# The engine that makes the low parts of the expert weights in the prologue

### What is the reference?

```python
h = patches @ W.T + b + pos                      # 128 x 196 tokens x 192
h = h + mamba_block(layernorm(h))                # in_proj, conv, scan, gate, out_proj
f = layernorm(h)
g = einsum('bsh,ehi->ebsi', f, routed_gate)      # 192 x 384 for each expert
u = einsum('bsh,ehi->ebsi', f, routed_up)
out_e = einsum('ebsi,eih->ebsh', silu(g) * u, routed_down)
h = h + shared_expert(f) + einsum('ebsh,bse->bsh', out_e, combine_w)
```

### What was edited?

The subtraction that makes a piece's low part is taken out of GpSimd's program and put into VectorE's, at the same places in the list of steps. GpSimd's own wait for the subtraction it has just done goes with it.

```diff
@@ block.gpsimd
-            def piece(n):
-
-                hi, lo, rows, _ = pieces[n]
-                pool.wait_ge(piece_hi, n + 1)
-                gp.tensor_tensor(lo, piece_raw[n % len(piece_raw)][rows, :], hi[rows], ALU.subtract).then_inc(piece_lo, 1)
-                pool.wait_ge(piece_lo, n + 1)
-
...
-            for n in range(PIECES):
-                steps[f"piece{n}"] = lambda g, n=n: piece(n)
@@ block.vector
+            def piece(n):
+
+                hi, lo, rows, _ = pieces[n]
+                dve.wait_ge(piece_hi, n + 1)
+                V.tensor_tensor(lo, piece_raw[n % len(piece_raw)][rows, :], hi[rows], ALU.subtract).then_inc(piece_lo, 1)
...
+            for n in range(PIECES):
+                steps[f"piece{n}"] = lambda g, n=n: piece(n)
```

### Where does the old version spend its time?

How to read it: one execution, slowest core, us unless ns; L and a number is a source line. 1 busy time by engine, 2 the same in 40 slices (tenths; PEclk the granted TensorE clock), 3 DMA queues, 4 the chain that set the end, 5 groups by cost and what they waited for, 6 DMA issues and landing times. The chain is left out here.

```text
span 572.9 us, 12621 instructions; the slowest of 8 cores (568.9 to 574.0 us)
## 1 busy us (share of the span) xinstructions
PE 508.2 (89%) x4437; PEld 362.2 (63%) x4437; DVE 492.0 (86%) x1249; ACT 358.6 (63%) x909; POOL 314.9 (55%) x348
## 2 busy tenths in 40 slices
PE   1967587799899999999999999999999998999985
PEld 1945354755668566866667666856686666665654
DVE  3779989779799999999999999989999999977553
ACT  2157387458664975777585966587558758655421
POOL 8557355413863585538734874376634655483422
PEclk9959669869999999999999999999999999999989
DMA  8645020000001200030002100120000000000100
GB/s 233 228 137 132 11 86 0 23 1 2 2 1 36 93 1 2 6 122 2 2 1 69 60 1 2 43 87 1 2 25 20 3 2 21 23 3 0 37 8 24
DMA packets 9734, 22.20 MB, mean 39 GB/s; under 512 B 1382, under 2 KB 4582, under 8 KB 9672
## 3 DMA queue, kind: packets, MB, share of 16 engines
q1 hardware_dynamic: 9672, 21.41, 12.4%
HBM read 16.59 MB, written 2.41 MB: 33 GB/s over the span
## 5 line engine op out<-in xcount | busy, mean ns | idle before, releaser
L572 POOL TENSOR_TENSOR resth_lo<-fh,resth_hi 128x8 f16<-128x8 f32 x96 | 29.4, 307 | 118.1 <-ACT fh_hi L771 118.0
L574 POOL TENSOR_TENSOR fh_lo<-fh,fh_hi 128x384 f16<-128x384 f32 x96 | 89.0, 927 | 0.0
L1010 DVE SCALAR_TENSOR_TENSOR conv<-xpad,cols,conv 128x392 f32<-128x392 f32 x96 | 84.7, 884 | 2.3
L763 ACT ACTIVATE ft<-gate 128x392 f32<-128x392 f32 x96 | 47.3, 493 | 54.8 <-PE gate L1544 53.1
L1562 PE MATMUL down<-down_hi,fh_hi 128*128 128x192 f16 x288 | 71.6, 248 | 10.2 <-DVE acc L1237 9.5
L1214 DVE SCALAR_TENSOR_TENSOR ft<-ft,gate 128x392 f32<-128x392 f32 x96 | 53.5, 557 | 24.0 <-ACT ft L763 23.6
L1564 PE MATMUL down<-down_hi,fh_lo 128*128 128x192 f16 x288 | 71.1, 247 | 0.0
L1563 PE MATMUL down<-down_lo,fh_hi 128*128 128x192 f16 x288 | 71.1, 247 | 0.0
L1223 DVE TENSOR_TENSOR fh<-ft,up 128x392 f32<-128x392 f32 x96 | 52.6, 548 | 0.5
L1320 PE MATMUL mix<-tok_hi,pat_hi 128*98 128x192 f16 x192 | 37.9, 261 | 14.6 <-ACT pat_hi L600 11.9
L771 ACT ACTIVATE fh_hi<-fh 128x384 f16<-128x384 f32 x96 | 49.4, 515 | 0.0
(11 more groups left out here) (298 smaller groups left out, 1785.3 us busy)
## 6 DMA issues: line engine op xcount, KB each, us to landing
patches<-in_patches SPq DMA_DIRECT2D x16, 588.0 KB, 6.4
out<-acc SPq DMA_DIRECT2D x8, 288.0 KB, 2.2
ft<-in_experts_gate SPq DMA_DIRECT2D x2, 384.0 KB, 3.6
fh<-in_experts_up SPq DMA_DIRECT2D x2, 384.0 KB, 3.7
acc<-h SPq DMA_DIRECT2D x8, 73.5 KB
conv<-in_tok_w SPq DMA_DIRECT2D x1, 576.0 KB, 3.8
y<-in_out_weights SPq DMA_DIRECT2D x1, 576.0 KB, 13.1
zb<-in_w SPq DMA_DIRECT2D x1, 547.0 KB, 10.1
```

What stands on the lines that cost most here:

```text
L574: gp.tensor_tensor(fh_lo[:, e % 2, k, :], fh[:, (t - 1) % 2, 0:MAIN], fh_hi[:, e % 2, k, :], ALU.subtract).then_inc(flo_ready.sem, 1)
L763: A(ft[:, t % 2, :], gate_ps[t % 2][:, 0:T], ACT.Tanh, scale=0.5).then_inc(ft_ready.sem, 1)
L1010: ins = V.scalar_tensor_tensor(out, xpad[:, k, :, tap:tap + TOKENS], col["conv_w"][:, TAPS * k + tap:TAPS * k + tap + 1], out, ALU.mult, A ...
```

### How fast was the old version?

| what | value |
|---|---|
| time, median of 3 runs | 575.24 us (574.97 to 576.43) |
| profiled execution: its own time | 575.95 us |
| its span, slowest core | 574.0 us (all cores 568.9 to 574.0) |
| TensorE matmul busy, page | 508.2 us, 89% |
| VectorE busy | 492.0 us, 86% |
| ScalarE busy | 358.6 us, 63% |
| GpSimd busy | 314.9 us, 55% |
| VectorE busy in 30:40, 40:50, 50:60, 60:70 us | 7.38, 9.76, 9.86, 8.85 us of 10 |
| TensorE busy in the same four stretches | 4.78, 9.21, 5.81, 4.26 us of 10 |

### Faster or slower?

New time over old: 1.0074, so slower.

The changed kernel takes 579.76 us (579.43 to 579.97, 4 runs) against 575.26 us (574.97 to 576.43, 4 runs): 4.5 us slower by the medians. The ratio over all runs is 1.0074, with a 95% interval of 1.006 to 1.0088. The page's first lines for the kernel after show that the sums hardly moved: VectorE has 491.2 us where it had 492.0, although 11 subtractions were added to it, and GpSimd has 22.6 us less than its 314.9.

The account below looks back on a forecast made before the run. Group 0's chain through VectorE was taken to set the pace. About 11 us of subtractions less 8 us of stalls left 3 us, overlapping the waits to 4 to 5 us late: 575.2 + 4.3 = 579.5 us, range 575.5 to 583.5.

Parts of the forecast that it names:

- VectorE's chain of group 0 sets the pace between 21 and 67 us, and GpSimd is not on the path: Where the change acts, group 0's chain through VectorE was to set the pace, busy nearly without a gap from 40 us.
- A subtraction costs 0.95 to 1.0 us on VectorE, 11 us in all: Work added to VectorE: 11 subtractions of 768 columns at 0.95 to 1.0 us each, about 11 us.
- About 8 us of stalls go, so 3 us stay against the change: VectorE's stalls behind GpSimd end, putting about 8 us back; the balance is 3 us against the change.
- Pieces 3 and 4 hold the output weights and `xa_lo` back by 4 us: VectorE waits for high parts ending at 33.51 and 35.11, so xa_lo starts about 4 us later than at 35.53.
- Piece 8 holds back the first taps: Its high part ended at 47.88 us and moves with xa_lo, so the convolution taps cannot start at 46.66.
- 4 to 5 us late at 70 us, and most of it reaches the end: Waits and balance overlap in group 0's chain; full pipeline work follows, so the kernel ends 4.3 us later.
- The way to the other side: Larger stalls end, waits fall where VectorE would have stalled, later stages absorb the rest: 573.5 us; chance of faster 0.11.

### Why was the prediction right?

The main cause is the order on VectorE. Each of its subtractions waits for a high part that ScalarE makes, and what stands behind it in VectorE's program, the chain of group 0, waits with it. In the changed kernel VectorE stands 6.9 us for high parts. With these waits alone put into the kernel before, no work moved, it took 583.17 us, 7.6 us more than the kernel before beside it (575.54). With five of the 11 subtractions moved behind steps where their high parts are done, the changed kernel took 576.38 us, and 3.7 of the 4.5 us of loss were back.

Point by point, with "the stretch" for the time from VectorE's first operation on TensorE's bias products (30 us) to the second group's normalization (68 us before, 72.5 after):

- *VectorE's chain of group 0 sets the pace between 21 and 67 us, and GpSimd is not on the path.* Right from 30 us on: the stretch grew by 4.44 us and the kernel by 4.50. Not before that: VectorE idles 2.8 us there for the bias products in either kernel, and it starts on them at 29.3 to 30.5 us before and 29.3 to 30.1 after, depending on the core. The first three subtractions cost nothing that the trace shows.
- *A subtraction costs 0.95 to 1.0 us on VectorE, 11 us in all.* Nearly right: nine took 0.89 to 0.96 us. Two lasted 2.62 and 2.18 us, beside GpSimd's own work on the patches and the base, and the prediction had not counted on that.
- *About 8 us of stalls go, so 3 us stay against the change.* This term was mis-sized. The two stalls that the prediction named did go (`dhalf` from 1.49 to 0.17 us, six taps from 6.33 to 3.81), but more went with them. In the stretch eight subtractions came, 7.6 us at 0.95, and VectorE's busy time still fell by 2.0 us: 9.6 us of stalls went, and the balance was 2 us in favour. Part of that is owed to the waits, as VectorE then stands idle while GpSimd works instead of being stalled by it: with the waits alone added, the same VectorE operations took 2.4 us less (32.28 against 34.63). With all but one of the waits away (five subtractions moved) the same eight raised VectorE's busy time in the stretch by 0.61 us and the kernel's time by 0.84, so about 7.0 us of stalls went against them. Either way the balance was under 1 us against the change, not 3.
- *Pieces 3 and 4 hold the output weights and `xa_lo` back by 4 us.* It was 3.0 us, measured from the bias products (8.61 against 5.63 us). The wait ahead of piece 3 was 2.73 us, but none came ahead of piece 4, whose buffer had been loaded earlier: its high part was done at 34.40 us, not 35.11.
- *Piece 8 holds back the first taps.* Right, but not alone: they start at 52.37 instead of 46.66 us. Three waits build up from there, of which the prediction named one: 0.53 us at piece 7, 0.85 at piece 8, and 2.78 at piece 9 in the middle of the taps. Between `xa_lo` and the taps 2.6 us more were lost, and the taps and what follows won 1.1 back, the stalls being gone.
- *4 to 5 us late at 70 us, and most of it reaches the end.* Right: 2.98 + 2.57 - 1.11 = 4.44 us by the trace, against 4.3 forecast. But the size is partly luck. The prediction let a wait of 4 us and a balance of 3 us overlap to 4.3. Measured, idle time in the stretch rose by 6.4 us and busy time fell by 2.0: the waits in all were larger than forecast, as those at pieces 7 and 9 had not been named, and the balance was smaller, and the two errors made up for each other.
- *The way to the other side* supposed that the waits would fall where VectorE would have stalled anyway. Some did, as VectorE's busy time shows. It wasn't enough: 2.0 us less busy against 6.4 us more idle.

That most of a delay in the prologue passes to the end holds over the five kernels that were changed. Against the kernel before, the stretch was longer by 0.53 us with five subtractions moved, 2.41 with two moved, 4.44 in the changed kernel, 7.57 with the waits alone and 15.59 with both engines subtracting, and the time by 0.84, 2.43, 4.50, 7.63 and 14.76. TensorE's granted clock does not explain it: in the kernel before one core was at 0.50 from 60 to 70 us, which is the lower of its two levels, 1.2 of 2.4 GHz, and another had 0.83 on average; they took 37.85 and 38.05 us for the stretch.

What stays open is where the last 0.8 us lie with five subtractions moved. VectorE's idle time in the stretch is that of the kernel before (3.34 against 3.42 us): the 1.94 us for the dt product are filled, and a new wait of 1.49 us stands at piece 6, as its buffer is freed later and the DMA lands later. No run took that wait away.

### What carries over to other kernels?

An operation that moves to another engine takes its wait along, and the wait holds back everything behind it in that engine's program. Place it where its input is already done, by the times in the trace, and not where it stood on the old engine; and look at whose buffer comes free later by it. Price the wait and the work apart: here the waits were nearly all of the loss, and the 7.6 us of extra work in the decisive stretch cost under 1 us, as the stalls that it replaced were about as long. And don't read the work from busy time alone: it held the stalls behind GpSimd too, and fell although work was added.

### What did the runs show of the hardware?

A VectorE operation of 3 or 24 columns that starts while a GpSimd subtraction runs can last until that subtraction ends. In the kernel before, `dhalf` (3 columns) ended at 35.39 us and GpSimd's operation at 35.36, and an operation of 24 columns ended at 41.82 and GpSimd's at 41.78. With the waits alone added, `rms_scaled` (3 columns) ended at 35.31 and GpSimd's at 35.28. All three take 0.15 to 0.18 us alone. The pair with 24 columns, and one that was not held, from the timelines of the kernel before:

```profile
40.15 1.63 POOL L508 TENSOR_TENSOR wgub_lo<-ft,wgb_hi 64x768 f16<-64x768 f32 x1 [1.37 <-ACT wgb_hi L782]
40.29 1.53 DVE L967 TENSOR_SCALAR sp<-sp 98x24 f32<-98x24 f32 x1
...
23.05 1.64 POOL L508 TENSOR_TENSOR down_lo<-fh,down_hi 128x768 f16<-128x768 f32 x1
23.09 1.14 DVE L898 BATCH_NORM_STATS2 stats<-h 98x6 f32<-98x192 f32 x4
```

The Trainium skill (SBUF — State Buffer, section "SBUF: two separate sides") calls this an exclusive lock on a port pair that the two engines share: between a GpSimd operation and a VectorE operation with two SBUF inputs or in a 2-port perf mode, the one that starts first holds the pair for its whole instruction and the other is blocked. In this trace these small operations end 0.03 to 0.04 us behind the one that they met, which agrees. A held subtraction of 768 columns ends later, 0.81 to 0.82 us behind, nearly its own full time.

It goes both ways. With both engines subtracting the same pieces, GpSimd's operation of 1.64 us, started 0.05 us behind VectorE's, took 2.41 us, while VectorE's kept its 0.96; VectorE's next, started while GpSimd's ran, took 2.39 us instead of 0.95.

Not every VectorE operation is held. `xa_lo`, which reads one input from PSUM, took 0.57 us at 35.53 in the kernel before, while GpSimd subtracted from 35.44 to 37.07 us, and 0.56 us elsewhere. Four batch-norm statistics, each of one input, took 1.14 us from 23.09 in the same kernel while GpSimd subtracted from 23.05 to 24.69, and 1.13 us in the changed kernel with GpSimd idle.

What such a stall costs depends on whether VectorE has work at that moment. The same GpSimd patch subtractions of 4.8 us met waiting in part when two of VectorE's subtractions alone were moved (VectorE busy 30.80 us in the stretch from 30 to about 70 us) and live work when five were moved (35.24 us, the same instructions).
